# One transpose for the maxima's rows, rows laid by DMA, a straight TensorE program and a new set-up

**Trace summary.** The page is one execution under the profiler, slowest core; times in us unless marked ns, Lnnn a source line. Parts: engine busy times, 40 slices in busy tenths (PEclk is TensorE's granted clock), DMA queues, the critical chain, the costliest instruction groups (busy, mean ns, idle before and its releaser), DMA issues.

```text
span 4801.1 us, 102107 instructions
## 1 busy us (share of the span) xinstructions
PE 4608.7 (96%) x29838; PEld 2533.9 (53%) x29838; DVE 3906.7 (81%) x8190; ACT 3317.4 (69%) x6657; POOL 4242.2 (88%) x1142
## 2 busy tenths in 40 slices
PE   5899999999999999999999999999999999999985
PEld 4555555555555555555555555555555555555532
DVE  4788888888888888888888888888888888888863
ACT  2567777777777777777767777767777777777654
POOL 1589999999999999999999999999999999999996
PEclk9899999999999999999999999999999999999987
DMA  1011111111111111111111111111111111111010
GB/s 33 23 45 45 50 32 45 32 45 45 49 32 45 32 45 45 49 32 45 32 45 45 49 32 45 32 45 46 49 32 46 31 45 49 45 32 49 24 40 14
DMA packets 92739, 191.77 MB, mean 40 GB/s; under 512 B 16744, under 2 KB 50920, under 8 KB 92400
## 3 DMA queue, kind: packets, MB, share of 16 engines
q1 hardware_dynamic: 92400, 186.45, 13.9%
HBM read 17.53 MB, written 16.78 MB: 7 GB/s over the span
## 4 chain that ended last, share of the span: by engine, by line
PE 85%; DVE 6%; ACT 4%; issue 3%; POOL 1%; SPq 0%; DVEq 0%; ACTq 0%; DMA 0%; POOLq 0%
PE ps_u L804 18%; PE ps_bank L769 13%; PE ps_bank L791 11%; PE ps_bank L755 10%; PE ps_bank L741 4%; PE ps_bank L679 4%; DVE max_part L1067 4%; PE ps_bank L690 3%; PE ps_bank L710 3%; ACT p L962 3%; PE ps_bank L813 3%; PE ps_bank L743 3%; PE ps_bank L744 2%; PE ps_bank L742 2%; DVE max_part L1051 2%
## 5 line engine op out<-in xcount | busy, mean ns | idle before, releaser
L645 POOL TENSOR_TENSOR p_sum<-p_sum,p 128x2048 f32<-128x2048 f32 x768 | 3510.8, 4571 | 363.6 <-ACT p L962 316.6
L1067 DVE TENSOR_REDUCE max_part<-ps_bank 128x1 f32<-128x512 f32 x4096 | 2570.5, 683 | 513.0 <-PE ps_bank L769 500.8
L962 ACT ACTIVATE p<-ps_bank 128x512 f32<-128x512 f32 x4096 | 2153.3, 612 | 564.4 <-PE ps_bank L791 553.4
L804 PE MATMUL ps_u<-p,rv 128*32 128x512 f32 x8192 | 996.8, 604 | 3.2 <-ACT u_sb L968 2.5
L769 PE MATMUL ps_bank<-k_stack,q_stack 63*128 63x512 f32 x4096 | 863.5, 451 | 65.4 <-DVE max_part L1067 17.7
L791 PE MATMUL ps_bank<-q_stack,k_stack 64*128 64x512 f32 x4096 | 839.8, 449 | 35.2 <-ACT p L962 20.2
L791 PEld LDWEIGHTS ps_bank<-q_stack,k_stack 64*128 64x128 f32 x4096 | 372.0, 186 | 518.9 <-ACT p L962 177.0
L645 POOL TENSOR_TENSOR p_sum<-p 128x2048 f32<-128x2048 f32 x128 | 584.1, 4563 | 69.3 <-ACT p L962 69.3
L769 PEld LDWEIGHTS ps_bank<-k_stack,q_stack 63*128 63x128 f32 x4096 | 372.4, 185 | 507.6 <-DVE max_part L1067 199.2
L755 PE MATMUL ps_bank<-v,p 128*128 128x129 f32 x4096 | 498.9, 277 | 2.6 <-ACT p L919 1.6
L755 PEld LDWEIGHTS ps_bank<-v,p 128*128 128x128 f32 x4096 | 471.9, 191 | 38.1 <-DVE t_front L1097 12.5
(11 more groups left out here) (139 smaller groups left out, 4475.8 us busy)
## 6 DMA issues: line engine op xcount, KB each, us to landing
k_stack<-k_hi SPq DMA_DIRECT2D x256, 128.0 KB, 2.6
q_stack<-q_hi SPq DMA_DIRECT2D x256, 128.0 KB, 2.8
x_sb<-in_x SPq DMA_DIRECT2D x32, 512.0 KB, 3.6
k_stack<-k_lo SPq DMA_DIRECT2D x128, 128.0 KB, 2.6
q_stack<-q_lo SPq DMA_DIRECT2D x128, 128.0 KB, 2.8
t_held<-t_front SPq DMA_DIRECT2D x32, 512.0 KB, 2.9
rqk<-tok_next SPq DMA_DIRECT2D x32, 512.0 KB, 3.6
t_core<-t_held SPq DMA_DIRECT2D x32, 512.0 KB, 3.9
```

The source lines that it names most:

```text
L645: pool.tensor_tensor(p_sum[:, phase % 2, :, :], before, p1[:, step % ring, :, :], ALU.add)\
L804: last = pe.matmul(ps_u[n * QUAD:(n + 1) * QUAD, :], rv[:, key_tile, :], p1[:, step % ring, n, :], start=(key_tile == 0), stop=(key_tile = ...
L962: act.activation(p1[:, step % ring, n, :], bank_of("scores", index // 2, n % 2), ACT.Exp, scale=scale1)\
L1067: dve.tensor_reduce(max_part1[:, phase % 2, i, n, half:half + 1], bank_of("max1", index // 2, side), AXIS.X, ALU.max)\
```

**Old kernel.**

| what | value |
|---|---|
| median of 3 runs | 4802.08 us (4799.98 to 4807.84) |
| the profiled execution: own time, span | 4802.95 us, 4801.1 us |
| mean granted TensorE clock | 0.986 |
| busy PE / POOL / DVE / ACT | 4608.7 (96%) / 4242.2 (88%) / 3906.7 (81%) / 3317.4 (69%) us |
| chain that ended last, by engine | PE 85%, DVE 6%, ACT 4%, issue 3%, POOL 1% |
| DMA issue to landing: k_stack, q_stack, x_sb | 2.6, 2.8, 3.6 us |

**Computes.**

```python
# x: (32, 128, 32, 32)
h = group_norm(x, norm_w, norm_b)                     # 8 groups
q, k, v = split(qkv_w @ h + qkv_b)
attn = softmax(q^T k / sqrt(128))                     # 1 head, 1024 x 1024 per image
x = x + proj_w @ (attn v) + proj_b
t = x as tokens                                       # (32, 1024, 128)
n = layer_norm(t)
sq, sk = n @ wq_s, n @ wk_s                           # 8 heads of 16
rv, rq = n @ wv_r, n @ wq_r                           # rv: 2 retrievers of 16
retrieved = softmax(sq sk^T / 4) rv                   # 8 heads, 1024 x 1024 each
gate = softmax over the 2 retrievers of (rq . (retrieved @ wk_ret)) / 4
t = t + (sum over retrievers of gate * retrieved) @ w_out
w_lora = NF4_TABLE[qidx] * scales                     # blocks of 16
t = t + layer_norm(t) @ w_lora^T @ W^T
```

**Change tried.** The transposes: a window of 128 columns of the maxima is transposed once, and gives one row of 128 queries on each of 8 (`max_tile0`) or 16 (`max_row1`) partitions; SyncE's DMA lays them side by side in the row. In the second attention the columns are now ordered head by head. `max_row0` is written by DMA, not by ACT. The TensorE program has no loop any more (`loop=False`), the others keep theirs. In set-up the loads are split over SyncE's and ACT's queues, x is loaded second, the q and k weights are transposed ahead of the others, and the decoding of the codes and the folding of the last weight are moved behind image 0's first maxima and values. The set-up tiles lie in `p1` in place of `p0`. All orders but POOL's are new lists; in SyncE's the store comes last, in place of between the row transfers. The orders of PE, ACT and DVE and small set-up hunks are cut here.

```diff
...
 SP_ORDER = """
-load.0@2 rows.1@0 take_rqk.0@0 store.0@-1 rows.2@0 stack.0@1 take.0@0 rows.3@0 hold.0@1 rows.0@1 stack.1@1
+stack.1@0 take_rqk.0@0 rows.1@0 rows.2@0 take.0@0 stack.0@1 hold.0@1 rows.3@0 load.0@3 row0.0@2 rows.0@1
+store.0@-1
...
-def in_order(nc, engine, order, images, stages, banks=None, links=None, section=SECTION):
+def in_order(nc, engine, order, images, stages, banks=None, links=None, section=SECTION, loop=True):
...
+    if not loop:
+        for b in range(last + 1 - images, first + images):
+            turn_of(b)
+        return
...
-        setup_tiles = p0[:, :, :].rearrange("p a (b n) -> p (a b) n", n=P)
+        p1 = sb("p1", [P, ring, GROUP, HALF])
+        setup_tiles = p1[:, :, :, :].rearrange("p a g (b n) -> p (a g b) n", n=P)
...
-        max_row1 = sb("max_row1", [QUAD, HALF], F32R)
+        max_row1 = sb("max_row1", [tiles_per_half * GROUP, P], F32R)
+        max_tile0 = sb("max_tile0", [tiles, P], F32R)
...
+                sp.dma_start(qkv_rows, qkv_w.rearrange("(t o) c -> o t c", o=P)).then_inc(qkv_loaded, 16)
+                sp.dma_start(x_sb[:, :], x_dram[0:1, :, :].rearrange("b c n -> (b c) n")).then_inc(x_loaded, 16)
...
-                sp.dma_start(x_sb[:, :], x_dram[0:1, :, :].rearrange("b c n -> (b c) n")).then_inc(x_loaded, 16)
...
+            @block.scalar
+            def _(act):
+                for to, source in ((proj_rows, proj_w), (wq_r_sb, wq_r), (wv_r_sb[:, :], wv_r), (ffn_rows, ffn_w),
+                                   (proj_bias, proj_b.partition_broadcast(P)), (wq_sb[:, :], wq_s),
+                                   (wk_sb[:, :], wk_s), (w_out_sb[:, :], w_out)):
+                    act.dma_start(to, source).then_inc(weights_loaded, 16)
+                act.dma_start(q_index, qidx).then_inc(codes_loaded, 16)
+                act.dma_start(block_scale[:, :], scales.rearrange("(o k) -> o k", o=P)).then_inc(codes_loaded, 16)
...
-                pe.wait_ge(weights_loaded, 16 * (12 + HEADS))
+                pe.wait_ge(qkv_loaded, 16)
+                for n in range(2):
+                    last = pe.transpose(ps_bank[:, 1, n * P:(n + 1) * P], qkv_rows[:, n, :], ident[:, :])
+                last.then_inc(qk_turned, 1)
+                pe.wait_ge(weights_loaded, 16 * (11 + HEADS))
...
-                pe.wait_ge(codes_decoded, 1)
...
-                        (lora, turned[:, 1, :]))):
...
-                link(dve.tensor_copy(q_value, q_index))
...
-                link(dve.tensor_reduce(lora, decoded.rearrange("p n c -> p c n"), AXIS.X, ALU.add))
...
+                def row0(b, index):
+                    sp.wait_ge(max_tile0_ready, 1 * (b + 1))
+                    wait(sp, filled["score0"], halves * tiles * b)
+                    sp.dma_start(max_row0[0:1, :].bitcast(F32), max_tile0[:, :].bitcast(F32)).then_inc(row0_moved, 16)
+
                 def rows(b, phase):
                     group, half = divmod(phase, halves)
                     sp.wait_ge(max_row1_ready, phases * b + phase + 1)
                     for pair in range(GROUP // 2):
-                        sp.dma_start(q_stack[ROWS - 1:2 * ROWS:ROWS, group * GROUP // 2 + pair,
-                                             half * HALF:(half + 1) * HALF].bitcast(F32),
-                                     max_row1[2 * pair:2 * pair + 2, :].bitcast(F32)).then_inc(rows_moved, 16)
+                        to = q_stack[ROWS - 1:2 * ROWS:ROWS, group * GROUP // 2 + pair, half * HALF:(half + 1) * HALF]
+                        heads = slice(2 * pair * tiles_per_half, 2 * (pair + 1) * tiles_per_half)
+                        sp.dma_start(to.bitcast(F32), max_row1[heads, :].bitcast(F32)).then_inc(rows_moved, 16)
...
-                        done = each if each == 16 else (half + 1) * each // halves
+                        done = each if each == 16 else each - 1 + half if name == "mixed_channels" else (half + 1) * each // halves
...
-                def max_rows0(b, half, at):
+                def max_rows0(b, index, at):
                     pe.wait_ge(max0_ready, 1 * (b + 1))
-                    out = open_bank(at[0], max_row0_ready, halves, half + 1)
-                    for i in range(tiles_per_half):
-                        last = pe.transpose(out[:, i * P:(i + 1) * P],
-                                            max_cols0[:, half * tiles_per_half + i:half * tiles_per_half + i + P], ident[:, :])
-                    last.then_inc(filled["max_rows0"], 1)
+                    out = open_bank(at[0], max_tile0_ready, 1, 1)
+                    pe.transpose(out[:, 0:P], max_cols0[:, 0:P], ident[:, :]).then_inc(filled["max_rows0"], 1)
...
-                        pe.wait_ge(max_row0_ready, halves * b + half + 1)
+                        pe.wait_ge(row0_moved, 16 * (b + 1))
...
+                    if b == 0 and query_tile == tiles - 1:
+                        pe.wait_ge(codes_decoded, 1)
+                        pe.matmul(ps_u[:, 0:P], lora, turned[:, 1, :], start=True, stop=True).then_inc(ffn_w_folded, 1)
...
                 def max_rows1(b, phase, at):
                     pe.wait_ge(max1_ready, phases * b + phase + 1)
                     out = open_bank(at[0], max_row1_ready, phases, phase + 1)
-                    for i in range(tiles_per_half):
-                        last = pe.transpose(out[:, i * P:(i + 1) * P], max_cols1[:, GROUP * i:GROUP * i + P], ident[:, :])
-                    last.then_inc(filled["max_rows1"], 1)
+                    pe.transpose(out[:, 0:P], max_cols1[:, 0:P], ident[:, :]).then_inc(filled["max_rows1"], 1)
 
                 def scores(b, n, at):
...
                def values(b, visit, at):
...
+                        pe.wait_ge(ffn_w_ready, 1)
...
-                }, banks)
+                }, banks, loop=False)
...
-                def max_rows0(b, half):
-                    act.wait_ge(filled["max_rows0"], halves * b + half + 1)
-                    act.copy(max_row0[0:QUAD, half * HALF:(half + 1) * HALF], bank_of("max_rows0", half)[0:QUAD, :])\
-                       .then_inc(max_row0_ready, 1)
+                def max_rows0(b, index):
+                    wait(act, row0_moved, 16 * b)
+                    act.wait_ge(filled["max_rows0"], 1 * (b + 1))
+                    act.copy(max_tile0[:, :], bank_of("max_rows0", 0)[0:tiles, 0:P]).then_inc(max_tile0_ready, 1)
...
-                    act.copy(max_row1[:, :], bank_of("max_rows1", phase)[0:QUAD, :]).then_inc(max_row1_ready, 1)
+                    act.copy(max_row1[:, :], bank_of("max_rows1", phase)[0:tiles_per_half * GROUP, 0:P]).then_inc(max_row1_ready, 1)
...
+                    if index == 0:
+                        act.wait_ge(ffn_w_ready, 1)
...
+                def decode_ffn_weight():
...
                def max0_last(b, index):
...
+                    if b == 0:
+                        decode_ffn_weight()
...
-                    dve.tensor_reduce(max_cols1[:, 0:tiles_per_half * GROUP].rearrange("p (i n) -> p i n", n=GROUP),
+                    dve.tensor_reduce(max_cols1[:, 0:tiles_per_half * GROUP].rearrange("p (n i) -> p i n", n=GROUP),
                                       max_part1[:, phase % 2, :, :, :], AXIS.X, ALU.max,
                                       negate=True).then_inc(max1_ready, 1)
...
+                        if b == 0 and n == 0:
+                            dve.wait_ge(ffn_w_folded, 1)
+                            dve.tensor_copy(ffn_w_sb[:, :], ps_u[:, 0:P]).then_inc(ffn_w_ready, 1)
...
```

More of the change, by code:

```diff
@@ L37 @@
 PE_ORDER = """
[L38 to L62, removed]
@@ L63 @@
-scores.61@0/05 max_rows1.0@1/3 max1.17@1/14 values.14@0 max1.18@1/23 scores.62@0/16 scores.63@0/04 max1.19@1/52
-turn_u.2@0/1 scores.0@1/36 scores.1@1/05 values.15@0 score0.6@2/4 score0.7@2/3 scores.2@1/60 scores.3@1/25
-max1.20@1/14 value0.0@2/3 max1.21@1/60 max1.22@1/12 max1.23@1/45 value0.1@2/3 value0.2@2/6
+max1.24@0/01 scores.4@0/23 scores.5@0/45 turn_den.3@-1/6 turn_u.3@-1/0 value0.3@1/2 scores.6@0/16 max1.25@0/34
+values.0@0 max1.26@0/52 scores.7@0/16 mixed_channels.0@-1/0 mixed_channels.1@-1/3 max1.27@0/41 max1.28@0/56
@@ new lines @@
+values.1@0 max1.29@0/20 scores.8@0/34 scores.9@0/15 out1.0@-1/6 out1.1@-1/2 score0.8@1/3 max1.30@0/04
+scores.10@0/15 score0.9@1/6 score0.10@1/2 scores.11@0/31 max1.31@0/50 scores.12@0/64 score0.11@1/2
+scores.13@0/35 scores.14@0/10 max_rows1.1@0/6 values.2@0 scores.15@0/42 max1.32@0/36 max1.33@0/51 score0.12@1/0
+max1.34@0/34 max1.35@0/62 values.3@0 ln2_channels.0@-1/5 ln2_channels.1@-1/1 scores.16@0/34 scores.17@0/60
+scores.18@0/25 ffn.0@-1/1 ffn.1@-1/3 max1.36@0/46 scores.19@0/01 result.0@-1/2 score0.13@1/5 scores.20@0/30
@@ new lines @@
+max1.37@0/41 max1.38@0/62 values.4@0 max1.39@0/53 scores.21@0/40 max1.40@0/16 den.0@0/2 max1.41@0/54
+scores.22@0/30 turn_u.0@0/1 score0.14@1/2 scores.23@0/63 max1.42@0/50 norm_mean.0@2/4 score0.15@1/2
+scores.24@0/65 max1.43@0/40 turn_den.0@0/3 value0.4@1/2 scores.25@0/46 scores.26@0/35 values.5@0 scores.27@0/04
```

(93 more changed lines are left out.)

49 lines of the change are left out of this document (9 added, 40 removed).

**Effect.** About level: a run takes 0.42% less time than it did.

The changed kernel takes 4781.04 us (median of 5 runs, 4780.83 to 4786.28), against 4802.08 before (also the median of 5 runs): a ratio of 0.9958, 95% interval 0.9945 to 0.9970. It is 21 us faster, where 80 had been forecast, and lies outside the range. The profiled execution has a span of 4779.3 us at a mean granted clock of 0.984.

What follows compares the result with a forecast made beforehand. TensorE was taken to set the pace, until DVE or POOL takes over. From 4802 us: transposes -75, loop edge -9, set-up -7, rows by DMA +11, giving 4722 us, range 4668 to 4775 us.

Steps and rivals of the forecast that it cites:

- Bound by TensorE: Middle of an image: TensorE busy 144.22 of 146 us, so a cut in its work should come out of every image.
- Transposes, -75 us: Maxima's transposes on TensorE: 19 of 24 per image go, 2.7 us per image, 85 us from 32, less 10 us.
- The 10 us given back for a stretch paced by DVE: Second attention's phase at 2407 to 2424 us, where DVE's max_part gives the pace: 10 us off the transposes' 85 us.
- Everything else in the change, -9 - 7 + 11 = -5 us together: Terms besides the transposes: TensorE's loop edge -9 us, set-up -7 us, rows by DMA +11 us over the whole run.
- The row by DMA: Rows travel by DMA, near 2.8 us, before scores may start; new orders mostly put work between: +11 us in all.
- The straight program, -9 us: TensorE's program without its loop: the back edge goes, 0.32 us per turn over some 29 turns, -9 us.
- The 0.32 us of "issue": Gap in the middle of a group of four transposes, once in the profiled image, taken as the loop's back edge.
- Set-up, -7 us: Image 0's statistics start near 15 us, not 22.34, with the DVE decode moved and two queues loading: -7 us.
- The strongest way to a slower kernel: SyncE issues row transfers behind the stack's twelve; scores wait 3.5 us per image, 112 us in all: 4823 us; slower 0.08.

**Why the prediction was wrong.**

Forecast were 4722 us and a range of 4668 to 4775; measured 4781. The side was right, the size was not.

**Bound by TensorE: right.** With 19 transposes per image put back into the changed kernel, their results unread, it took 4844 us in place of 4781: nothing was absorbed. That holds for the new orders; with the orders of before it does not hold in every stretch, as the next step shows.

**Transposes, -75 us: 63 us measured,** by the same run. The forecast took 19 x 0.14 us from the chain, the mean of a group; put back they cost 2.04 us per image, 0.11 each, and the one that stays in each group costs 0.26. The 10 us given back for a stretch paced by DVE were not needed in the new orders. With the orders of before they would have been too few: the second attention's transposes alone, 12 of the 19, brought 14 us there. Most of what they saved was waited away in one stretch ahead of the first attention's transposes, and some 12 of the 14 us came from a gap at TensorE's loop, 0.45 us per image, that vanished with them.

**Everything else in the change, -9 - 7 + 11 = -5 us together: +42 us measured,** the 4844 us against 4802 (+40 against the 4804 us of the kernel before measured beside it). These terms are for the straight program, for set-up, and for the row by DMA with the waits of the new orders. This is the step that failed, and it makes 47 of the 59 us of the miss. In it:

- The row by DMA, taken with the waits of the orders at 11 us in all, was the term sized most wrongly. In the kernel before, its scores began 1.9 us after their transposes. Adding the first attention's single transpose and its row transfer, with the orders of before, took the kernel from 4790 to 4846 us: the scores follow the transpose after 2.7 us, 1.8 of them the transfer from issue to landing, and TensorE, which takes its matmuls in order, stops 1.56 us longer in each image, more than the 0.77 us of transposes that it saves. The rest was a slower branch at the loop's edge, 1.49 us per image, and in 6 of 27 images a granted clock of half behind the stop, some 1.6 us each. With straight programs, where no branch is in it, all the single transposes and the row's transfer together took the kernel from 4818 to 4843 us.
- With the new orders it pays. They put 15 us of other work between the transposes (2276.54 us in one image) and the scores (2291.98 us), and the wait for the row falls to 1.9 us in all between 300 and 4400 us. All of the change without new orders and set-up took 4843 us, with them 4781; set-up's part in that was not tried alone, but the two kernels are level after it (below). But the work moved there finds ACT and DVE not ready: the time of max1, max0 and rqkv, waits with it, grew by 2.9 us per image, with 1.2 us less elsewhere; the trace names ACT's exponentials for 0.6 us of it, the rest is too short to be named. So of 2.15 us of transposes 0.45 us are left.
- The straight program, -9 us: wrong in sign when taken alone, 4818 us against 4804. The 0.32 us of "issue", 0.45 on average, was a wait for instructions behind the loop's branch and went, but at a dozen places where TensorE is held by a semaphore 0.07 to 0.1 us came on top; the trace points to waits that became instructions of their own. In the changed kernel it pays all the same: with the loop put back that took 4809 us, as the branch then takes 1.3 to 3.8 us in place of 0.36, and the granted clock falls to half behind it in 8 of 27 images.
- Set-up, -7 us: image 0's statistics did start at 15.55 us in place of 22.34, and nothing of it reached the end. About 1 us of it was gone by the first transposes of the maxima, with TensorE's granted clock at 0.90 in place of 1.00 between 24 and 40 us. The rest was lost as the first row's transfer stood behind the load of x, which waited for DVE behind the moved decode. By the stacks' first transfers, 108.54 us against 108.52, the two kernels were level. With the row's transfer put ahead of the load the kernel took 4776.5 us, so 4.5 of the 7 us were there to be had.

**The strongest way to a slower kernel,** scores waiting 3.5 us per image for the row, was real with the orders of before at 1.56 to 1.69 us. SyncE's queue had a part in it, by another way than was forecast: with the new orders the row's transfer stands behind the load of x and goes out 11.9 us after the transpose in every image; put ahead of the load, it goes out after 0.79 us. Amid the run that is worth 0.2 us ahead of the scores and nothing in the image's length, as the scores come 15 us behind the transpose either way; in image 0 the scores start 4 us sooner by it.

The main cause of the measured outcome: the transposes' 63 us are real, and 42 of them are paid for what came with them. With the orders of before, the row that travels by DMA costs more than it saves (56 us on top of the second attention's part alone, the slower branch and the clock's falls included); the new orders hide it, and TensorE waits for ACT and DVE elsewhere. How the 42 us divide between row, orders and straight program stays open: each of them was worth something else beside the others, and no run has the new orders with the transposes and rows of before.

For the branch, the Trainium skill's page "Runtime: NRT & Kernel Launch", section "Instruction fetch mechanics", says that a taken branch whose target isn't in the engine's small window of instructions forces a fetch before execution can go on, and that instructions come in 16 KiB blocks. The trace agrees: with the loop put back into the changed kernel, the branches of 1.3 to 3.8 us end 1.35 to 1.52 us after a packet of 16,384 bytes has landed, in all 27 turns. The same section draws from it that kernels prefer full unrolling; here that depended on the rest, 14 us slower in the kernel before and 28 us faster in the changed one.

**What to carry to other kernels.**

When the busiest engine runs in order and is 99% busy, price a change by the gap that it puts in front of that engine's next instruction, not only by the instructions that it takes away: here 0.8 us saved cost a stop of 1.6 us. Putting the removed work back with its result unread tells at once what the saving was worth and what everything else cost. Where a list of work is moved on TensorE to hide a transfer, look at whether the engines that empty its banks keep up in the place it came from and in the place it went to.
